# TensorE's order in an attention kernel: near-bias of both pairs of heads moved behind both shifted scores, next to the values

## Chip, cores and metric

The kernel runs on all 8 cores of one Trainium2 chip. Each core computes one of the 8 sequences of the batch; the cores don't talk to each other. The metric is device time in microseconds of the slowest core, lower is better.

## What is computed

One pre-norm transformer layer on `x` of shape (8, 512, 256), float32: attention with 32 heads of 8 dimensions and a relative-position bias that is shared by all heads, then a gated feed-forward layer whose weights are quantised to three values per group of 64.

```python
xn = layernorm(x)
q, k, v = heads(xn @ wq.T), heads(xn @ wk.T), heads(xn @ wv.T)     # 32 heads of 8
scores = q @ k.T / sqrt(8) + rel_bias                              # (32, 512, 512) per sequence
x = x + merge(softmax(scores) @ v) @ wo.T
gate, up = split(layernorm(x) @ ternary(w_gate_up).T)              # 256 -> 2 x 1024
x = x + rms_norm(silu(gate) * up) @ ternary(w_proj).T
```

`ternary(w)` takes, for each 64 weights, the mean of their magnitudes as a scale and rounds weight over scale to -1, 0 or 1.

## The kernel before

A core works in three stages. The first (to about 48 us) normalises x and makes Q, K and V. The third (from about 182 us) is the output projection and the feed-forward layer. The change lies in the second stage, the attention.

**Units.** The 32 heads are 16 pairs (`u` = 0 to 15), and two pairs make a group (`g` = 0 to 7, four heads). Pair A of a group is u = 2g, pair B is u = 2g + 1. A *key tile* is 128 of the 512 keys, `kt` = 0 to 3; "g2k0" below is group 2, key tile 0. Two passes are made over the scores.

**First pass, the row maxima.** For each pair, 8 *tiles* (4 query tiles by 2 heads; `t7.4` is tile 4 of pair 7): TensorE makes 128 queries x 512 keys of scores (`scores`, L858), and VectorE (DVE) adds the bias and takes the maximum of each row (`maxima`, L754). Once a pair's 8 tiles are done, GpSimd (POOL) splits its maxima into three bf16 parts (`split_max`, L731 to L734), TensorE transposes them (`max_T`, L863, `MAX7` for pair 7), ScalarE (ACT) copies them (`copy_max`, L780), and a DMA puts them as rows into the operand of the second pass.

**Second pass.** For each pair and key tile TensorE makes 128 keys x 512 queries of scores for two heads, with far bias and maxima already in the operands (`shifted`, L878, two full-width matmuls), adds the bias near the diagonal (`near`, L887, eight matmuls, each 32 columns wide in the array), ACT takes the exponential of both heads in one instruction (`exponentials`, L808), and TensorE multiplies by V (`values`, L908, recorded as eight matmuls, each 16 columns wide; `V1.3` is group 1, key tile 3). Below, shA and nA are `shifted` and `near` of pair A, shB and nB of pair B.

**What waits for what.** PSUM has 8 banks. Three (0 to 2) are taken in turn by tiles, MAX and HAT (below): a turn waits until the turn three before it was read, by DVE, or by ACT's copy. Banks 3, 4 hold pair A's second-pass scores, banks 5, 6 pair B's, one copy only: `shifted` of a pair waits for the exponential of that pair's key tile before. Bank 7 collects the values. `values` waits for pair B's exponential, and the exponential of pair A waits for the values two key tiles before.

**Weights between.** Eight batches of feed-forward weights are quantised in the shadow of the attention: ACT takes magnitudes and signs (`magnitudes`, L305 and L306), DVE makes scales and thresholds in eight pieces, one behind each tile of one pair (`scales`, L313 to L331), POOL makes the quantised weights in four pieces (`hat`, L715 to L723, three pieces after each `split_max`), TensorE transposes them (`weights_T`, L850, `HAT0` to `HAT5`), and ACT copies them out (`copy_hat`, L795 and L797). Batch b's magnitudes wait until batch b - 2 is finished by POOL (L723).

**The order.** Every engine works its instructions off in the order written. `tensor_order` writes TensorE's: a rate table (`AHEAD`) says how many tiles must have been issued at each half step of the second pass, and MAX and HAT follow at set places among the tiles. ACT goes through the same list: a copy where the list has MAX or HAT, an exponential where it has `near`, a batch of magnitudes ahead of the tiles named in `MAGS_AT`:

```python
for kind, n, i in TENSOR_ORDER:
    if (n, i) in MAGS_AT and kind == "tile":
        d["magnitudes"](act, MAGS_AT[n, i])
    if kind == "near":
        exponentials(n, i)
```

Some key tiles of the list, with the magnitudes (mag) that ACT does there:

```
g2k0: t7.2 shA t7.3 nA mag5 t7.4 shB t7.5 MAX6 nB V1.3
g2k1: t7.6 shA t7.7 nA t8.0 shB t8.1 HAT1 nB V2.0
g2k3: t8.7 shA t9.0 nA t9.1 shB mag6 t9.2 nB V2.2
g3k0: t9.3 HAT2 shA t9.4 nA t9.5 MAX8 shB t9.6 nB V2.3
g4k2: t12.3 shA t12.4 nA t12.5 MAX11 shB t12.6 nB V4.1
g4k3: t12.7 shA t13.0 nA t13.1 shB t13.2 nB V4.2
g5k1: t13.7 HAT4 shA t14.0 nA t14.1 shB t14.2 nB V5.0
g6k1: t15.7 MAX15 shA nA shB nB V6.0
g6k2, g6k3, g7k1 to g7k3: shA nA shB nB, values
g7k0: shA nA V6.3 shB nB
```

Of the kernel before, what the change touches and what calls it, by code (L numbers as in the profile page):

```python
# [15 lines left out]
T = S // P  # L16
C = D // P
GH = 4
NG = H // GH
# [74 lines left out]
def tensor_order():  # L94


    order, position, issued, step = [], 0, 0, 0

    def tiles(n):
        nonlocal position, issued  # L100
        while position < len(TURNS) and (issued < n or TURNS[position][0] != "tile"):
            issued += TURNS[position][0] == "tile"
            order.append(TURNS[position])
            position += 1

    def ahead(step):

        for (step0, n0), (step1, n1) in zip(AHEAD, AHEAD[1:]):
            if step0 <= step < step1:
                return round(n0 + (n1 - n0) * (step - step0) / (step1 - step0))  # L110
        return NP * UNIT

    def shifted(u, kt):
        nonlocal step
        tiles(ahead(step))
        order.append(("shifted", u, kt))
        tiles(ahead(step + 0.5))
        order.append(("near", u, kt))
        step += 1

    for t in range(T):
        order.append(("project_v", t, 0))

    for u, kt in ((0, 0), (0, 1), (1, 0), (1, 1)):
        shifted(u, kt)
    for g in range(NG):
        for kt in range(2 if g == 0 else 0, T):
            before = T * g + kt - 1
            if g == 0:
                order.append(("values", 0, kt - 2))  # L130
            shifted(2 * g, kt)

            early = g == NG - 1 and kt == 0
            if early:
                order.append(("values", before // T, before % T))
            shifted(2 * g + 1, kt)
            if g and not early:
                order.append(("values", before // T, before % T))
        if g == 0:
            order.append(("values", 0, T - 2))  # L140
    return order + [("values", NG - 1, T - 1)]


TENSOR_ORDER = tensor_order()

NEAR_OF = {(u, kt): n for n, (_, u, kt) in enumerate(s for s in TENSOR_ORDER if s[0] == "near")}
# [1172 lines left out]
```

## Time and profile before

| | us |
|---|---|
| median of 3 runs | 229.88 (229.46 to 230.15) |
| profiled execution, device time | 228.8 |
| profiled execution, span of the slowest core (core 2) | 227.0 |
| spans of the other cores | 224.0 to 225.7 |
| TensorE matmul busy | 187.2 (82% of the span) |
| VectorE busy | 154.5 (68%) |
| ScalarE busy | 112.0 (49%) |
| GpSimd busy | 94.0 (41%) |
| granted TensorE clock, mean | 0.900 of 2.4 GHz |

The profile is one execution on the chip, read on its slowest core; times inside it are counted from the start of its span. A granted clock of 1.00 is 2.4 GHz, 0.50 is 1.2 GHz. A matmul's recorded duration reaches past the start of the next, so what one costs is read from start to start.

### The profile page before, as it was taken

To read this page: it belongs to the slowest core of one execution; us is meant where nothing else is said; L and a number is where in the kernel's file an instruction comes from. 1 tells how busy PE (TensorE), PEld (TensorE's weight loads), DVE (VectorE), ACT (ScalarE), POOL (GpSimd) and SP (SyncE) were. 2 spreads that over 40 slices of the span, in tenths; PEclk is the share of its full clock that TensorE was granted. 3 is DMA by queue.
4 is the path that set the end of the run, shared out by engine and by line. 5 is a ranking of instruction groups with operands and counts; after the bars stand their busy time and mean duration, and the time that the engine had idled before them with its cause. 6 is when DMAs were issued, how large, how long until landed. Compare 5 with 4: busy or idle time off the path is not lost.

```text
span 227.0 us, 3989 instructions; the slowest of 8 cores (224.0 to 227.0 us)
## 1 busy us (share of the span) xinstructions
PE 187.2 (82%) x1392; PEld 78.7 (35%) x1392; DVE 154.5 (68%) x440; ACT 112.0 (49%) x173; POOL 94.0 (41%) x147
## 2 busy tenths in 40 slices
PE   2589576459896879989995799999699967999993
PEld 0454411012121223323231133333112234888882
DVE  2857499729599998999899377777800379722321
ACT  3023350012645658868874375857458752353430
POOL 3505006190954979398919486100100002433341
PEclk9999955555599999999999699999679999999999
DMA  6972442942400130040130040100201000000101
GB/s 117 291 57 59 151 142 38 326 161 73 171 1 1 56 113 14 3 149 30 49 121 12 0 150 28 50 24 0 69 5 48 26 1 0 3 0 0 49 1 46
DMA packets 8929, 14.94 MB, mean 66 GB/s; under 512 B 1380, under 2 KB 5581, under 8 KB 8909
## 3 DMA queue, kind: packets, MB, share of 16 engines
q1 hardware_dynamic: 6445, 10.37, 15.7%
q0 software_dynamic: 624, 2.36, 3.5%
q10 hardware_dynamic: 1840, 1.96, 2.9%
q8 instruction: 11, 0.18, 0.3%
q14 instruction: 9, 0.07, 0.1%
HBM read 10.65 MB, written 3.93 MB: 64 GB/s over the span
## 4 chain that ended last, share of the span: by engine, by line
PE 48%; DVE 19%; POOL 9%; DMA 9%; ACT 6%; issue 5%; SPq 3%; ACTq 0%; POOLq 0%; DVEq 0%
DVE ps L754 9%; PE ps L878 9%; PE ps L908 9%; PE ps L858 8%; PE ps L1209 6%; PE ps L1222 5%; PE ps L887 4%; DMA q_op<-max_rows 4%; DMA eyes<-in_eyes 3%; ACT probs L808 2%; DMA k_op<-parts_scr 2%; PE ps L597 2%; SPq L253 2%; POOL w_dif L721 1%; POOL w_big L715 1%
## 5 line engine op out<-in xcount | busy, mean ns | idle before, releaser
L754 DVE CUSTOM_DVE_ANT_0 ps<-ps,toep 128x512 f32<-128x512 f32 x128 | 86.9, 703 | 20.3 <-PE ps L858 19.6
L808 ACT ACTIVATE probs<-ps 128x1024 f32<-128x1024 f32 x64 | 65.0, 1023 | 43.4 <-PE ps L887 43.1
L858 PE MATMUL ps<-k_op,q_op 72*128 72x512 bf16 x128 | 53.8, 439 | 4.5 <-DVE row_max L754 3.8
L878 PE MATMUL ps<-q_op,k_op 123*128 123x512 bf16 x128 | 42.1, 413 | 7.2 <-DMA q_op<-max_rows 5.8
L908 PE MATMUL ps<-probs,v_st 128*16 128x512 f32 x256 | 36.5, 636 | 0.4 <-ACT probs L808 0.4
L858 PEld LDWEIGHTS ps<-k_op,q_op 72*128 72x128 bf16 x128 | 12.6, 101 | 49.2 <-DVE row_max L754 33.4
L887 PE MATMUL ps<-near_t,hot 96*32 96x160 bf16 (+2 forms) x512 | 21.7, 243 | 0.0
L715 POOL TENSOR_TENSOR w_big<-w_big,w_sgn 128x768 bf16<-128x768 bf16 x8 | 13.1, 1642 | 14.9 <-DVE w_big L331 14.9
L754 DVE DVE_READ_ACCUMULATOR2_ANT row_max<- 128x1 f32 x128 | 18.0, 141 | 0.0
L1039 DVE RECIPROCAL sums_T<-sums_T 96x128 f32<-96x128 f32 (+1 forms) x5 | 7.1, 1424 | 15.8 <-DMA sums_T<-ctx_scr 15.8
L878 PEld LDWEIGHTS ps<-q_op,k_op 123*128 123x128 bf16 x128 | 10.3, 100 | 21.2 <-issue 9.6
L887 PEld LDWEIGHTS ps<-near_t,hot 96*32 96x32 bf16 x512 | 8.0, 96 | 27.7 <-issue 27.6
L1081 DVE TENSOR_TENSOR probs<-probs,ps 128x256 f32<-128x256 f32 x16 | 6.7, 420 | 15.3 <-PE ps L1209 13.7
L1209 PE MATMUL ps<-xnT,w_guT 128*128 128x256 f16 x128 | 16.4, 273 | 0.7 <-ACT xnT L1132 0.7
L731 POOL CAST max_parts<-row_max 128x8 bf16<-128x8 f32 x16 | 3.3, 204 | 32.8 <-DVE row_max L754 23.9
L1222 PE MATMUL ps<-w_pT,probs 128*128 128x256 f32 x64 | 16.7, 383 | 0.0
L1008 POOL TENSOR_TENSOR rstd<-var_eps,consts 128x1 f32<-128x1 f32 x4 | 2.4, 605 | 31.5 <-DVE var_eps L1060 31.5
L331 DVE TENSOR_TENSOR w_big<-w_abs,w_edge 128x256 bf16<-128x256 bf16 x24 | 14.5, 603 | 0.0
L1027 POOL TENSOR_TENSOR probs<-probs 128x256 f32<-128x256 f32 x12 | 8.7, 725 | 13.1 <-ACT probs L1150 13.1
L1139 ACT ACTIVATE probs<-ps 128x256 f32<-128x256 f32 x16 | 6.2, 384 | 15.5 <-PE ps L1209 15.5
L1209 PEld LDWEIGHTS ps<-xnT,w_guT 128*128 128x128 bf16 x128 | 12.4, 98 | 3.8 <-ACT xnT L1132 0.8
L721 POOL TENSOR_TENSOR w_dif<-w_big,w_bf 128x768 bf16<-128x768 bf16 x8 | 13.2, 1644 | 0.6
(112 smaller groups left out, 228.8 us busy)
## 6 DMA issues: line engine op xcount, KB each, us to landing
q_op<-parts_scr SPq DMA_DIRECT2D x24, 96.0 KB
k_op<-parts_scr SPq DMA_DIRECT2D x21, 96.0 KB
ctx_scr<-ctx_sb SPq DMA_DIRECT2D x7, 256.0 KB, 2.0
parts_scr<-split SPq DMA_DIRECT2D x3, 384.0 KB, 4.5
w_raw<-in_w_gu ACTq DMA_DIRECT2D x1, 1024.0 KB, 10.3
w_raw<-in_w_gu POOLq DMA_DIRECT2D x1, 1024.0 KB, 8.8
w_raw<-in_w_p POOLq DMA_DIRECT2D x1, 1024.0 KB, 11.0
wqk<-in_wqk_t SPq DMA_DIRECT2D x1, 512.0 KB, 7.0
```

The costliest lines, as they stand in the source:

```text
L331: nc.vector.tensor_tensor(g3(w_big[:, b % 2])[:, groups], g3(w_abs[:, b % 2])[:, groups], col(w_edge[:, groups]), ALU.is_gt).then_inc(d["s ...
L715: chain.link(nc.gpsimd.tensor_tensor(w_big[:, b % 2], w_big[:, b % 2], w_sgn[:, b % 2], ALU.mult))
L721: chain.link(nc.gpsimd.tensor_tensor(w_dif[:], w_big[:, b % 2], w_bf[:, b % 2], ALU.subtract))
L754: nc.vector.tensor_tensor_reduce(out=ps[:, bank, :], in0=ps[:, bank, :], in1=toep[:, P * qt:P * qt + S][:, ::-1], scale=1.0, scalar=-3.0e3 ...
L808: nc.scalar.activation(probs[:, kt % 2, 2 * pair:2 * pair + 2, :], ps[:, bank:bank + 2, :], ACT.Exp).then_inc(exp_done, 1)
L858: nc.tensor.matmul(ps[:, bank_of("tile", u, i), :], q_op[0:QK_ROWS, head, P * qt:P * qt + P], k_op[0:QK_ROWS, head, :], start=True, stop=T ...
L878: last = nc.tensor.matmul(ps[:, SHIFT_BANK + 2 * pair + s, :], k_op[0:ALL_ROWS, head, P * kt:P * kt + P], q_op[0:ALL_ROWS, head, :], start ...
L887: last = nc.tensor.matmul(ps[32 * j:32 * j + 32, SHIFT_BANK + 2 * (u % 2) + s, lo:hi], hot[:], near_t[:, off:off + hi - lo], start=False, ...
L908: last = nc.tensor.matmul(ps[32 * h:32 * h + VW, CTX_BANK, :], v_st[:, kt, GH * g + h, :], probs[:, kt % 2, h, :], start=(kt == 0), stop=( ...
L1027: nc.gpsimd.tensor_tensor(sq_sum, sq_sum, squares[n % 2], ALU.add).then_inc(sq_added, 1)
L1209: last = nc.tensor.matmul(ps[:, banks[n % 2], 0:HALF_S], w_guT[:, i % C, first:first + P], x_T[:, i, cols], start=(i == 0), stop=(i == 2 * ...
L1222: last = nc.tensor.matmul(ps[:, DOWN[half][v], 0:D], hidden_T[n % 3][:, P * v:P * v + P], w_pT[:, j, :], start=(j == 0), stop=(j == NF - 1 ...
```

## The change

For the key tiles of groups 1 to 7, but for g7k0, the near-bias of pair A no longer follows its own shifted scores. Both pairs' shifted scores come first, with the tiles (and MAX and HAT) between as they were, then nA, nB and the values follow without anything between. Group 0 and g7k0 keep their order. So 27 key tiles change, for instance:

```
g2k0 before: t7.2 shA t7.3 nA mag5 t7.4 shB t7.5 MAX6 nB V1.3
g2k0 after:  t7.2 shA t7.3 mag5 t7.4 shB t7.5 MAX6 nA nB V1.3
```

No instruction is added or removed. ACT's list is made from the same order, so its exponential of pair A moves with nA, behind any magnitudes or copies that stood between nA and nB.

```diff
+    def both_shifted(g, kt):
+
+        nonlocal step
+        for pair in range(2):
+            tiles(ahead(step))
+            order.append(("shifted", 2 * g + pair, kt))
+            tiles(ahead(step + 0.5))
+            step += 1
+        order.append(("near", 2 * g, kt))
+        order.append(("near", 2 * g + 1, kt))
+
...
             before = T * g + kt - 1
+            early = g == NG - 1 and kt == 0
             if g == 0:
                 order.append(("values", 0, kt - 2))
-            shifted(2 * g, kt)
-
-            early = g == NG - 1 and kt == 0
-            if early:
-                order.append(("values", before // T, before % T))
-            shifted(2 * g + 1, kt)
-            if g and not early:
+            if early or g == 0:
+                shifted(2 * g, kt)
+                if early:
+                    order.append(("values", before // T, before % T))
+                shifted(2 * g + 1, kt)
+            else:
+                both_shifted(g, kt)
                 order.append(("values", before // T, before % T))
```

## Rows read from the trace of the kernel before

**Rows 1.** Busy time by stretch: us, each engine's busy us, clock, DMA.
```profile
62.35:126.05 63.70, 53.91 (x499) 16.92 (x499) 60.90 (x178) 41.94 (x56) 45.26 (x61) 1.00 0.15 49
126.05:158.79 32.74, 32.51 (x305) 10.46 (x305) 24.06 (x68) 21.60 (x28) 11.65 (x22) 0.95 0.13 44
158.79:182.15 23.36, 20.61 (x202) 4.66 (x199) 6.99 (x9) 15.38 (x18) 0.78 (x4) 0.85 0.11 36
```

**Rows 2.** Chain that ended last, in time: start, us, what.
```profile
103.12 1.71 POOL w_all L723
104.93 0.84 ACT w_abs L305
...
107.32 1.07 ACT w_guT L795 x2
...
110.89 0.68 DVE ps L754
...
118.94 1.65 POOL w_big L715
...
126.05 0.22 PE ps L863
...
181.08 1.03 ACT probs L808
...
182.15 1.10 PE ps L908 x8
```

**Rows 3.** Timeline of TensorE in g4k3: start, us, instruction.
```profile
137.27 0.39 PE L858 MATMUL ps<-k_op,q_op 72*128 72x512 bf16 x1
137.49 0.60 PE L878 MATMUL ps<-q_op,k_op 123*128 123x512 bf16 x2
137.93 0.38 PE L858 MATMUL ps<-k_op,q_op 72*128 72x512 bf16 x1
138.24 0.32 PE L887 MATMUL ps<-near_t,hot 96*32 96x160 bf16 x8
138.49 0.39 PE L858 MATMUL ps<-k_op,q_op 72*128 72x512 bf16 x1
...
139.46 0.32 PE L887 MATMUL ps<-near_t,hot 96*32 96x160 bf16 x8
139.56 1.07 PE L908 MATMUL ps<-probs,v_st 128*16 128x512 f32 x8
140.56 0.39 PE L858 MATMUL ps<-k_op,q_op 72*128 72x512 bf16 x1
```

**Rows 4.** Timeline of ScalarE, with what ended its idle time.
```profile
91.77 1.02 ACT L808 ACTIVATE probs<-ps 128x1024 f32<-128x1024 f32 x1 [1.05 <-PE ps L887]
92.69 0.83 ACT L305 ACTIVATE w_abs<-w_raw 128x768 bf16<-128x768 f32 x1
...
104.00 1.02 ACT L808 ACTIVATE probs<-ps 128x1024 f32<-128x1024 f32 x1 [1.06 <-PE ps L887]
...
106.42 1.00 ACT L808 ACTIVATE probs<-ps 128x1024 f32<-128x1024 f32 x1
...
138.61 1.02 ACT L808 ACTIVATE probs<-ps 128x1024 f32<-128x1024 f32 x1 [1.06 <-PE ps L887]
```

**Rows 5.** Timeline of GpSimd: the last piece of weight batch 3.
```profile
90.70 1.64 POOL L723 TENSOR_TENSOR w_all<-w_bf,w_dif 128x768 bf16<-128x768 bf16 x1
```

**Rows 6.** Timeline of TensorE: two long waits, and shA of g2k1.
```profile
82.84 0.62 PE L850 MATMUL ps<-id_bf,w_all 128*128 128x128 bf16 x8 [1.29 <-DVE row_max L754]
...
93.98 0.60 PE L878 MATMUL ps<-q_op,k_op 123*128 123x512 bf16 x2
...
161.18 0.27 PE L863 MATMUL ps<-id_neg,max_parts 128*24 128x128 bf16 x1 [2.01 <-POOL max_parts L734]
```

**Rows 7.** Busy time by stretch, as rows 1: g6k1 and g6k3.
```profile
161.18:165.80 4.62, 4.62 (x30) 0.88 (x30) 2.69 (x2) 2.30 (x3) 0.00 (x0) 0.50 0.12 35
169.11:171.53 2.42, 2.42 (x32) 0.59 (x29) 0.00 (x0) 1.79 (x3) 0.00 (x0) 1.00 0.00 0
```

## The prediction, made before the change was run

> **What bounds the kernel now.** I read busy time by stretch first, then the chain of work that ended last, then the timelines of TensorE, ScalarE and GpSimd along that chain. The attention after group 0 falls into three stretches [rows 1]. From 62 to 126 us DVE is busy 60.90 of 63.70 us, TensorE only 53.91: DVE, and GpSimd through the chain, set the pace. From 126 to 159 TensorE is busy 32.51 of 32.74: there it is the bound. From 159 to 182 no tiles are left; TensorE is busy 20.61 of 23.36, and 2.01 of what is missing is one wait [rows 6]. The reader is to see in the chain [rows 2] that the first stretch hangs on a chain through three engines: POOL finishes weight batch 4 (103.12 + 1.71), ACT then takes batch 6's magnitudes (104.93), an exponential and HAT2's copies (107.32), TensorE goes on, DVE works from 110.89 on with no break until POOL may start at 118.94, and POOL's pieces let MAX10 start at 126.05. A microsecond gained by TensorE alone before 126 is not on that chain; one lost by ACT is.
>
> **What the change takes away: two switches of the array per key tile.** In a key tile at full clock [rows 3] a full-width tile costs 0.22 us from start to start (137.27 to 137.49), the shifted pair 0.44, but a tile in front of `near` 0.31 (137.93 to 138.24): 0.09 to go over to narrow matmuls. `near` in front of a tile costs 0.25 (138.24 to 138.49), in front of values 0.10 (139.46 to 139.56); I take 0.13 for a moved nA, between the two and near the lower. So before: 0.22 + 0.44 + 0.31 + 0.25 + 0.22 + 0.44 + 0.31 + 1.10 (nB and values) = 3.29, which is 140.56 - 137.27. After: 0.22 + 0.44 + 0.22 + 0.22 + 0.44 + 0.31 + 0.13 + 1.10 = 3.08. The saving is 0.21.
>
> The Trainium skill has the rule behind this ("TensorEngine Tiling (Array Packing)", section Key Properties): a change of tiling mode, not merely of tile, drains the TensorE. By that rule alone, at the price of these rows, 27 key tiles x 0.21 = 5.7 us would go and the kernel would be clearly faster; by the sum below only about a quarter of it reaches the end. That is a rival.
>
> **What it moves: ACT's two exponentials now start back to back.** Before, A's exponential ran under shB. Now it can't start before shB is done. That closes a loop for each pair of PSUM banks: shB, the narrow run, exponential A, exponential B, next shB. Its links: `near` to exponential 0.37 (138.24 to 138.61 [rows 3, 4]); from one exponential to the next ACT instruction 0.92 (91.77 to 92.69 [rows 4]); the last exponential 1.03 and 0.04 to TensorE's next start (181.08 + 1.03 to 182.15 [rows 2]).
> - With tiles: 0.44 (shB) + 0.31 (tile) + 0.37 + 0.92 + 1.03 + 0.04 = 3.11. That is level with TensorE's 3.08, so a plain key tile takes 3.11: gain 0.18.
> - Without tiles: 0.44 + 0.09 + 0.37 + 0.92 + 1.03 + 0.04 = 2.89. Such a key tile takes 2.42 now [rows 7]: a loss of 0.47 each.
>
> **62 to 126 us: +1.9.** TensorE's saving is covered here by DVE's work, worth nothing. But two batches of magnitudes stand between nA and nB and so come ahead of exponential A.
> - mag5, g2k0. Its wait is POOL's batch 3, done at 90.70 + 1.64 = 92.34 [rows 5]. Now exponential A goes first (91.77) and the magnitudes wait for no one. After: magnitudes from about 92.45 (a lag of 0.10, as 103.12 + 1.71 to 104.93), 1.49 long (104.93 to 106.42 [rows 2, 4]), MAX6's copy, estimated 0.14, then exponential A from 94.08 to 95.10. shA of g2k1, now at 93.98 [rows 6], waits until 95.15: 1.17 late, and behind it t7.7, for which DVE, with one tile in hand, runs dry. Bounds: 0 if DVE's queue hides all of it, 1.17 if none; I take 0.9, as DVE is the bound. POOL's batch 4 hangs on that DVE work, so it is done 0.9 later.
> - mag6, g2k3. Its wait is that batch 4. Before: exponential A at 104.00, magnitudes at 104.93, B at 106.42, HAT2's copies 107.32 to 108.39. After: both exponentials stand behind the magnitudes, one pitch of 0.92 more in front of the copies, which free the bank of MAX8, which stands before shB. Then nA comes in front of the next tile (0.13). DVE's start at 110.89 moves by 0.9 + 0.92 + 0.13 = 1.95. Bounds: 0 to 2.2.
> - From there DVE's pieces and POOL's run as before; MAX10, now at 126.05, comes 1.9 later (mag7 already stands ahead of nA). What was hidden under the wait for MAX10, nA of g4k0, now comes behind it.
>
> **126 to 159 us: -0.2.** Nine places to count: nA of g4k0 behind the wait at the lower clock, +0.2; g4k1 -0.2; g4k2 +0.28, as MAX11 waits for POOL in the same way and nA again moves behind that wait; g4k3 -0.18; g5k1 +0.28, as ACT must copy the context, then HAT4, behind two exponentials, and t14.2 takes HAT4's bank; g5k0, g5k2, g5k3, g6k0 about -0.14 each (a MAX or HAT and its bank take part of 0.18). Sum -0.2; bounds -1.5 (0.18 x 8) and +0.6.
>
> **159 to 182 us: +2.3.** The wait for MAX15 stays. g6k1 and g6k2 run mostly at half clock, where TensorE needs 4.42 (4.62 less MAX15's 0.20 [rows 7]) and ACT's loop doesn't bind; they gain 0.24 together. g6k3's shB then waits for exponential B until 169.86. V6.3 follows one loop later, 172.75; g7k0, in its old order, puts shB behind it (1.02), 173.77; from there 0.53 + 0.37 + 1.03 + 0.04 to shB of g7k1, 175.74; then three loops of 2.89, 178.63, 181.52 and, for V7.3, 184.41. It starts at 182.15 now [rows 2]: +2.26. Bounds: 1.8 (the two slow key tiles gain more) and 3.0. What follows, to the end of the span, has no changed instruction; it moves as a whole.
>
> **Sum.** 1.95 - 0.2 + 2.25 = +4.0, on the profiled execution 228.8 + 4.0 = 232.8. The median of the runs shown is 1.1 above that execution, so 233.9.
>
> The DMA queues carry the same transfers. SP's next rows of maxima stand behind the store of the context, whose copy is late with the rest; they are issued key tiles ahead of use, and I count nothing; without that cover each would add what it is late.
>
> **Rivals.**
> 1. Faster: the narrow run is all that counts, the exponentials keep up. For it: 0.21 is really there in each key tile. It needs exponential A to be done before TensorE wants the banks again, and decides where the loop (2.89, 3.11) is shorter than TensorE's order; in rows it is longer without tiles. Price -0.21 x 27 = -5.7, 224.2.
> 2. The tail only: DVE's and POOL's slack hide the late exponentials of g2k0 and g2k3, MAX10 stays at 126.05. For it: DVE's 2.8 us of idle time in that stretch [rows 1]. Against it: the chain has ACT on it at 104.93. Then -0.2 + 2.25 = +2.05, 231.9; with 8 full gains of 0.18, 230.7.
> 3. The clock falls. A wait of 2.01 was followed by 0.50 [rows 6, 7], one of 1.29 in the other stretch by none (1.00 over that stretch) [rows 1, 6]. The new waits are near 1.2 (g2k1) and 1.0 (before MAX8), and 0.5 per loop in the tail. A fall in the tail makes a key tile some 4.2 (4.42 less 0.26) instead of 2.89: three of them +3.8, 237.7.
> 4. Gain and loss cancel: rival 2 with half the tail's loss, within 0.3% of 229.9.
>
> **Chances.** The forecast 0.55 (its own range 232.3 to 235.3), rival 2 0.22, rival 3 0.10, rival 1 0.07, rival 4 0.06. 0.3%, 0.7 us, is about what a measurement of this kernel can tell from no change. Faster 0.07, same 0.06, slower 0.87. The range takes in the forecast and rival 2 and the nearer part of rival 3: 230.6 to 236.3.
>
> **What would show it.** In the changed kernel's timeline: nA, nB and values start 0.13 and 0.10 apart; plain key tiles take 3.1; in g6k3 and g7k1 to g7k3 shB starts 0.04 after the end of exponential B, 2.89 apart; magnitudes 5 and 6 stand ahead of both exponentials; MAX10 starts near 128. I am wrong if MAX10 stays at 126 (rival 2), if V7.3 starts less than 1 us later after t15.7 than now (rival 1), or if clocks of 0.50 stand at new places (rival 3).

## The result, and the profile after

The changed kernel takes 234.4 us (median of 4 runs, 233.63 to 235.25), beside 230.0 us (229.46 to 230.62) for the kernel before in the same comparison. The ratio is 1.019, with a 95% interval of 1.015 to 1.024: slower by 4.4 us. The profiled execution took 233.63 us, 4.8 more than the one of before. Its slowest core is core 1, with a span of 231.8. The profiles of two experiments below (the magnitudes earlier in the kernel before, and the six key tiles) are of executions more than 1.5% longer than the fastest of the same kernel, so only stretches are read from them, no time.

Line numbers after are those of before plus 12. The first fence is the changed kernel by stretch, core 1, columns as in [rows 1]. The first three lines are the same three stretches as there, cut at the same instructions (MAX10, the last score tile t15.7, V7.3); the next three are shorter pieces, and the last line is one of core 0, which the last section needs.

```profile
62.40:129.96 67.56, 55.61 (x488) 17.64 (x486) 59.37 (x174) 40.17 (x54) 45.06 (x60) 0.90 0.15 46
129.96:163.63 33.67, 32.38 (x312) 11.03 (x313) 23.61 (x68) 21.56 (x28) 11.65 (x22) 0.93 0.13 43
163.63:186.99 23.36, 17.72 (x202) 4.62 (x199) 8.19 (x10) 16.05 (x19) 0.78 (x4) 1.00 0.11 36
...
110.00:115.00 5.00, 4.65 (x33) 1.45 (x34) 2.03 (x7) 2.97 (x5) 4.42 (x4) 0.66 0.00 0
130.00:134.30 4.30, 4.30 (x29) 1.10 (x30) 1.04 (x3) 2.47 (x4) 1.40 (x1) 0.50 0.00 0
142.23:145.34 3.11, 3.11 (x36) 1.02 (x33) 2.69 (x8) 1.93 (x3) 2.54 (x6) 1.00 0.09 32
...
109.00:114.00 5.00, 5.00 (x54) 1.55 (x42) 4.18 (x14) 4.24 (x5) 3.72 (x6) 1.00 0.20 69
```

Against [rows 1] the first stretch grew by 3.86 (63.70 to 67.56), the second by 0.93 (32.74 to 33.67), and the tail not at all (23.36 both times). But the tail (the third stretch) of before ran at a clock of 0.85 and this one at 1.00: TensorE is busy 17.72 instead of 20.61 and yet the tail is no shorter. The time went into waiting.

ScalarE's timeline of the changed kernel, core 1 (start, us, instruction, idle time before it and what ended it), answers to [rows 4]:

```profile
92.57 0.84 ACT L317 ACTIVATE w_abs<-w_raw 128x768 bf16<-128x768 f32 x1 [1.23 <-POOL w_all L735]
...
94.20 1.91 ACT L820 ACTIVATE probs<-ps 128x1024 f32<-128x1024 f32 x2
...
105.93 0.84 ACT L317 ACTIVATE w_abs<-w_raw 128x768 bf16<-128x768 f32 x1 [1.08 <-POOL w_all L735]
...
107.41 1.92 ACT L820 ACTIVATE probs<-ps 128x1024 f32<-128x1024 f32 x2
109.22 1.07 ACT L807 COPY w_guT<-ps 128x512 bf16<-128x512 bf16 x2
...
179.19 1.94 ACT L820 ACTIVATE probs<-ps 128x1024 f32<-128x1024 f32 x2 [0.96 <-PE ps L899]
182.09 1.94 ACT L820 ACTIVATE probs<-ps 128x1024 f32<-128x1024 f32 x2 [0.96 <-PE ps L899]
```

Both batches of magnitudes now stand in front of a pair of exponentials, which are recorded together ("x2"). In the second case HAT2's copies stand behind all of it: 109.22 is 3.29 after the magnitudes began, where [rows 2] has 2.39 (104.93 to 107.32). In the tail ACT waits 0.96 per key tile, works 1.94, and the period is 2.90 (179.19 to 182.09).

TensorE's timeline of the same core, same columns, shows the other side:

```profile
95.26 0.60 PE L890 MATMUL ps<-q_op,k_op 123*128 123x512 bf16 x2 [1.12 <-ACT probs L820]
...
108.56 0.59 PE L890 MATMUL ps<-q_op,k_op 123*128 123x512 bf16 x2 [0.47 <-ACT probs L820]
...
110.35 0.23 PE L875 MATMUL ps<-id_neg,max_parts 128*24 128x128 bf16 x1 [0.76 <-ACT w_guT L807]
...
129.96 0.27 PE L875 MATMUL ps<-id_neg,max_parts 128*24 128x128 bf16 x1 [4.32 <-POOL max_parts L746]
...
131.54 0.61 PE L899 MATMUL ps<-near_t,hot 96*32 96x96 bf16 x14
...
133.91 0.61 PE L870 MATMUL ps<-k_op,q_op 72*128 72x512 bf16 x1
...
142.23 0.39 PE L870 MATMUL ps<-k_op,q_op 72*128 72x512 bf16 x1
142.45 0.60 PE L890 MATMUL ps<-q_op,k_op 123*128 123x512 bf16 x2
142.89 0.59 PE L870 MATMUL ps<-k_op,q_op 72*128 72x512 bf16 x2
143.34 0.60 PE L890 MATMUL ps<-q_op,k_op 123*128 123x512 bf16 x2
143.78 0.38 PE L870 MATMUL ps<-k_op,q_op 72*128 72x512 bf16 x1
144.09 0.40 PE L899 MATMUL ps<-near_t,hot 96*32 96x160 bf16 x14
144.28 0.59 PE L920 MATMUL ps<-probs,v_st 128*16 128x512 f32 x1
...
145.34 0.39 PE L870 MATMUL ps<-k_op,q_op 72*128 72x512 bf16 x1
...
166.03 0.22 PE L875 MATMUL ps<-id_neg,max_parts 128*24 128x128 bf16 x1 [2.01 <-POOL max_parts L746]
...
181.18 0.61 PE L890 MATMUL ps<-q_op,k_op 123*128 123x512 bf16 x2 [0.31 <-ACT probs L820]
...
184.09 0.60 PE L890 MATMUL ps<-q_op,k_op 123*128 123x512 bf16 x2 [0.31 <-ACT probs L820]
...
186.99 1.05 PE L920 MATMUL ps<-probs,v_st 128*16 128x512 f32 x8 [1.05 <-ACT probs L820]
```

From 142.23 to 145.34 is g4k3, the key tile of [rows 3]: one run of narrow matmuls instead of two, and 3.11 instead of 3.29. That is what the change set out to do, and it does it. At 95.26, 108.56 and 110.35 stand waits for ACT (1.12, 0.47 and 0.76) that are longer than what a key tile saves, and in the tail pair B's shifted scores (181.18, 184.09) wait for pair B's exponential in each key tile.

**One core is not enough here.** The eight cores run the same program and differ in their start-up and in where their clock falls. Cut at fixed instructions, though, the same stretch repeats from core to core, mostly to a few hundredths of a microsecond where the clock agrees. So the table gives medians over the eight cores of a profiled execution, lowest and highest in brackets. MAX5 to MAX10 is from start to start, the tail from t15.7 to V7.3, and the last column from t15.7 to the end of the span.

| | MAX5 to MAX10 | MAX10 to t15.7 | tail | t15.7 to end |
|---|---|---|---|---|
| before | 40.08 (40.07–40.21) | 32.73 (32.69–33.39) | 21.93 (20.47–23.38) | 68.08 (65.33–68.37) |
| after | 42.39 (42.39–44.11) | 33.67 (33.60–33.68) | 24.30 (23.36–24.40) | 69.14 (68.17–69.21) |
| difference | +2.31 | +0.94 | +2.37 | +1.06 |

The three stretches behind MAX5 give 2.31 + 0.94 + 1.06 = +4.3; the medians of the runs differ by 4.4. The second stretch has two groups of cores in the kernel before: five take 32.7, and cores 0, 1 and 5 take 33.4. On those three the clock was already at 0.50 when MAX10 started, as it was on all eight cores of the changed kernel. Between cores with the same clock there, the second stretch grew by 0.29; the other 0.65 of its 0.94 is the clock. TensorE of the kernel before, core 2, behind MAX10; then the stretch in which core 2 still has the full clock, and the whole g4k0 from MAX10 on for core 0 of before and core 1 of after:

```profile
126.05 0.22 PE L863 MATMUL ps<-id_neg,max_parts 128*24 128x128 bf16 x1 [3.74 <-POOL max_parts L734]
...
127.00 0.46 PE L887 MATMUL ps<-near_t,hot 96*32 96x96 bf16 x8
...
129.09 0.61 PE L858 MATMUL ps<-k_op,q_op 72*128 72x512 bf16 x1
...
126.05:126.85 0.80, 0.80 (x4) 0.27 (x4) 0.00 (x0) 0.26 (x1) 0.80 (x1) 1.00 0.00 0
...
123.91:127.61 3.70, 3.70 (x21) 0.77 (x21) 1.03 (x3) 1.28 (x2) 1.45 (x1) 0.50 0.00 0
...
129.96:133.91 3.95, 3.95 (x29) 1.02 (x29) 1.04 (x3) 2.12 (x3) 1.44 (x1) 0.50 0.00 0
```

The tail needs the clock beside it. By stretch, t15.7 to V7.3, in the kernel before on cores 5, 0 and 1, and then V7.3 to the end on core 3:

```profile
159.47:179.94 20.47, 17.73 (x202) 4.42 (x198) 7.09 (x9) 15.18 (x18) 0.78 (x4) 1.00 0.12 41
...
157.30:179.25 21.95, 19.21 (x202) 4.62 (x199) 7.17 (x9) 15.26 (x18) 0.78 (x4) 0.92 0.11 38
...
157.24:180.56 23.32, 20.58 (x202) 4.66 (x198) 6.90 (x8) 15.39 (x18) 0.78 (x4) 0.85 0.11 36
...
178.40:224.50 46.10, 39.62 (x260) 31.24 (x260) 20.66 (x62) 16.74 (x46) 13.53 (x20) 0.95 0.04 12
```

The kernel before has one core with a tail at full clock (20.47), four at 0.92 and three at 0.85. The changed kernel has two at full clock (23.36, the third line of the first fence) and six at 0.93 (24.30 to 24.40). So at equal full clock the new order costs 23.36 - 20.47 = 2.89 in the tail. To the end of the span the difference of the medians is only 1.06, since three cores of before also ran slower behind V7.3 (46.0 to 46.3 instead of 44.8), and none of after did.

### The profile page after: what moved, and what is told of

Read it like the earlier page. It is cut to its first block, busy times and chain, and to the rows that moved or that the text cites. A ratio compares the mean times of both kernels' runs of the same rounds, so it can differ in the third digit from the quotient of the medians.

```text
span 231.8 us, 3989 instructions; the slowest of 8 cores (227.3 to 231.8 us)
## 1 busy us (share of the span) xinstructions
PE 186.1 (80%) x1392; PEld 80.1 (35%) x1392; DVE 154.2 (67%) x440; ACT 111.1 (48%) x173; POOL 94.7 (41%) x147
## 3 DMA queue, kind: packets, MB, share of 16 engines
HBM read 10.65 MB, written 3.93 MB: 63 GB/s over the span
## 4 chain that ended last, share of the span: by engine, by line
PE 45%; DVE 12%; POOL 11%; ACT 11%; DMA 8%; issue 7%; SPq 2%; ACTq 0%; POOLq 0%; DVEq 0%
PE ps L890 9%; PE ps L870 9%; PE ps L920 7%; ACT probs L820 7%; PE ps L1221 6%; PE ps L1234 5%; DVE ps L766 5%; PE ps L899 4%; DMA q_op<-max_rows 3%; DMA eyes<-in_eyes 3%; POOL w_big L727 2%; DMA k_op<-parts_scr 2%; POOL w_big L729 2%; POOL w_dif L733 2%; PE ps L609 2%
## 5 line engine op out<-in xcount | busy, mean ns | idle before, releaser
L820 ACT ACTIVATE probs<-ps 128x1024 f32<-128x1024 f32 x64 | 62.4, 1021 | 42.9 <-PE ps L899 42.8
L870 PE MATMUL ps<-k_op,q_op 72*128 72x512 bf16 x128 | 51.6, 448 | 4.6 <-DVE row_max L766 3.8
L920 PE MATMUL ps<-probs,v_st 128*16 128x512 f32 x256 | 38.0, 649 | 1.1 <-ACT probs L820 1.1
L890 PEld LDWEIGHTS ps<-q_op,k_op 123*128 123x128 bf16 x128 | 9.2, 101 | 28.7 <-ACT probs L820 14.1
L899 PE MATMUL ps<-near_t,hot 96*32 96x160 bf16 (+2 forms) x512 | 17.0, 244 | 0.0
L899 PEld LDWEIGHTS ps<-near_t,hot 96*32 96x32 bf16 x512 | 8.6, 98 | 15.6 <-issue 15.5
L343 DVE TENSOR_TENSOR w_big<-w_abs,w_edge 128x256 bf16<-128x256 bf16 x24 | 13.4, 558 | 0.0
```

Source lines behind the costliest of these rows:

```text
L343: nc.vector.tensor_tensor(g3(w_big[:, b % 2])[:, groups], g3(w_abs[:, b % 2])[:, groups], col(w_edge[:, groups]), ALU.is_gt).then_inc(d["s ...
L820: nc.scalar.activation(probs[:, kt % 2, 2 * pair:2 * pair + 2, :], ps[:, bank:bank + 2, :], ACT.Exp).then_inc(exp_done, 1)
L870: nc.tensor.matmul(ps[:, bank_of("tile", u, i), :], q_op[0:QK_ROWS, head, P * qt:P * qt + P], k_op[0:QK_ROWS, head, :], start=True, stop=T ...
L890: last = nc.tensor.matmul(ps[:, SHIFT_BANK + 2 * pair + s, :], k_op[0:ALL_ROWS, head, P * kt:P * kt + P], q_op[0:ALL_ROWS, head, :], start ...
L899: last = nc.tensor.matmul(ps[32 * j:32 * j + 32, SHIFT_BANK + 2 * (u % 2) + s, lo:hi], hot[:], near_t[:, off:off + hi - lo], start=False, ...
L920: last = nc.tensor.matmul(ps[32 * h:32 * h + VW, CTX_BANK, :], v_st[:, kt, GH * g + h, :], probs[:, kt % 2, h, :], start=(kt == 0), stop=( ...
```

## The experiments

The theory: near-bias of pair A gained 0.18 per plain key tile (one without MAX or HAT) where TensorE is the bound, and lost more in three places where it made ACT late: the magnitudes of g2k0 and of g2k3, which came ahead of exponentials they used to follow, and the tail, where the loop through both exponentials is longer than TensorE's order. The rivals: all of the loss is the tail; or all of it is the clock.

**The tail put back.** The change, but with the old order in the key tiles that have no score tiles between:

```diff
-            if early or g == 0:
+            if early or g == 0 or step >= 50:
...
+            if g and not early:
                 order.append(("values", before // T, before % T))
```

The second edit keeps the values in place for key tiles in the old order; it stands in each edit of this condition below, and is not printed again.

> The change, but the six key tiles without score tiles (g6k1 to g6k3, g7k1 to g7k3) keep their old order. Theory (the loop of the two exponentials sets these key tiles at 2.89 us against 2.42): the stretch from the last tile to V7.3, 23.4 to 24.4 us on the cores of the changed kernel, goes back to what the cores of the kernel before show, 20.5 without a fall of the clock to 23.4 with a long one; the median comes to 231.5 to 233.4, say 232.4. Rival (the tail costs nothing, as the slowest core of the two profiles has 23.36 in both, and all the loss lies ahead of the last tile): 234.4.

Measured: 231.61 us (10 runs), ratio to before 1.006 [1.002, 1.010]. Stretches: 43.84 (42.43–44.03), 33.67, tail 20.48, t15.7 to end 66.07. The tail is back to the full-clock value of before, and 2.8 of the 4.4 us are back. What stays is in the stretches ahead; five cores, three more than in the changed kernel, ran at a lower clock behind MAX8 and took 43.8 or more there.

**Batches 5 and 6 of the magnitudes placed later.** The change, with two entries of `MAGS_AT` moved so that ACT does them behind the exponentials:

```diff
-... (7, 4): 5, (9, 2): 6, ...
+... (7, 6): 5, (9, 3): 6, ...
```

> The change, with batches 5 and 6 of the magnitudes moved on by a few tiles, behind both exponentials of g2k0 and g2k3. Theory (ACT's order is what delays MAX10): from MAX5 to MAX10 42.4 us becomes about 40.1 as before, 232.1 in all, and no core shows the clock falling near 110 us. Rival (TensorE's order itself, nA behind the waits for MAX7, MAX8 and MAX10, delays it): 42 us stays, 234.

Measured: 234.13, 1.017 [1.009, 1.025]; MAX5 to MAX10 41.53 (41.50–43.15). Both numbers miss: 0.86 of the 2.31 came back, not all, and on three cores the clock still fell behind MAX8. By steps, MAX6 to MAX7 took 8.15 (9.14 in the changed kernel, 8.01 before), so batch 5 is explained; MAX7 to MAX8 took 8.81 (8.71 and 7.80), so nothing of batch 6 came back. ScalarE's timeline of this kernel, core 0, says why:

```profile
107.02 1.94 ACT L820 ACTIVATE probs<-ps 128x1024 f32<-128x1024 f32 x2 [1.18 <-PE ps L899]
108.84 0.84 ACT L317 ACTIVATE w_abs<-w_raw 128x768 bf16<-128x768 f32 x1
...
110.31 1.07 ACT L807 COPY w_guT<-ps 128x512 bf16<-128x512 bf16 x2
```

The magnitudes went from ahead of both exponentials to between them and HAT2's copies. For the copies that is the same: they still have two exponentials and the magnitudes in front.

**Both together**, the two edits above:

> The change with both edits: old order in the key tiles without score tiles, magnitudes 5 and 6 behind both exponentials. Theory (these are the two large losses and they add): 230.2, between 229.5 and 231, no clear difference from the kernel before. Rival (a third loss, or the two don't add): above 231.

Measured: 230.84, 1.003 [0.999, 1.007], in the range expected. But MAX5 to MAX10 is 41.52, not the 40.1 of before, for the reason just given; tail 22.01 (20.47–22.01), to the end 66.79. The change with its two costs partly undone can't be told from the kernel before.

**Batch 6 placed one tile further.** The changed kernel, so that HAT2's copies come ahead of the magnitudes:

```diff
-... (7, 4): 5, (9, 2): 6, ...
+... (7, 6): 5, (9, 4): 6, ...
```

> The change, with batch 5 of the magnitudes behind both exponentials of g2k0 and batch 6 moved on further, behind HAT2's copies in g3k0. Theory (what was left after the first move is HAT2's bank, held until ACT has done both exponentials, the magnitudes and the copies): from MAX7 to MAX8 8.8 us becomes 7.9 as in the kernel before, from MAX5 to MAX10 41.5 becomes 40.6, and no core shows the wait and the fall of the clock near MAX8. Rival (TensorE's order alone costs that microsecond): 8.8 stays.

Its ScalarE timeline, core 5:

```profile
106.53 1.94 ACT L820 ACTIVATE probs<-ps 128x1024 f32<-128x1024 f32 x2 [1.18 <-PE ps L899]
108.62 1.07 ACT L807 COPY w_guT<-ps 128x512 bf16<-128x512 bf16 x2 [0.15 <-PE ps L862]
109.58 0.86 ACT L317 ACTIVATE w_abs<-w_raw 128x768 bf16<-128x768 f32 x1
```

Measured, one run: MAX5 to MAX10 40.45 (40.44–40.46), MAX7 to MAX8 7.62, and no core at a lower clock behind MAX8. 1.94 of the 2.31 are back, by two entries of ACT's list alone, with TensorE's new order in place, and as expected. So 1.94 of the loss between MAX5 and MAX10 is where the magnitudes stand in ACT's order. The other 0.37 was not tried: MAX8 to MAX9 takes 7.11 here and 6.88 before, MAX9 to MAX10 10.92 and 10.73. The time was 231.31, beside 228.78 for the kernel before on that chip: the tail is still the new one.

**ACT's order alone, from the other side.** The kernel before, TensorE's order untouched, with the magnitudes placed earlier, ahead of the exponentials:

```diff
-... (7, 4): 5, (9, 2): 6, ...
+... (7, 3): 5, (9, 0): 6, ...
```

> The kernel before, TensorE's order untouched; only ACT takes magnitudes 5 and 6 ahead of pair A's exponential (a tile or two earlier), as the change makes it do. Theory: MAX5 to MAX10 goes from 40.1 to about 42, 231.8 in all. Rival (the magnitudes are innocent, TensorE's new order is needed for the loss): 230.0, and 40.1 from MAX5 to MAX10.

ScalarE's timeline of this kernel, core 3:

```profile
104.43 0.84 ACT L305 ACTIVATE w_abs<-w_raw 128x768 bf16<-128x768 f32 x1 [1.93 <-POOL w_all L723]
...
105.91 1.92 ACT L808 ACTIVATE probs<-ps 128x1024 f32<-128x1024 f32 x2
107.72 1.07 ACT L795 COPY w_guT<-ps 128x512 bf16<-128x512 bf16 x2
```

The pattern of the changed kernel stands here too: magnitudes, both exponentials, copies, 3.29 from first to last start. MAX5 to MAX10 is 41.66 (41.62–41.77): 1.58 of the 2.31 without moving a single matmul. The time, however, was 230.5, 1.002 [0.998, 1.007], where 231.8 was expected. A cost of 1.58 would be a ratio of 1.0069, just outside the interval. Why the end moved less than the stretch was not settled. In the one profile of this kernel five of eight cores keep the full clock over the tail, where the kernel before has one, and t15.7 to the end is 66.48 instead of 68.08. That would offset the 1.58, but one execution doesn't show it.

**The tail alone.** The order before, with the new one only where no score tiles are left:

```diff
-            if early or g == 0:
+            if early or g == 0 or step < 50:
...
```

> The kernel before, with the new order in the six key tiles without score tiles alone (g6k1 to g6k3, g7k1 to g7k3). Theory (the loop of two exponentials): nothing moves up to the last tile (40.1 us from MAX5 to MAX10, 32.7 to 33.4 from there to the last tile); from the last tile to V7.3 23.4 us where the clock stays up and 24.3 where it falls, against 20.5 and 21.9 to 23.4 before; some +2 us, 232. Rival (the tail is a wash): 230.

Measured: 231.89 (before there 230.53), 1.005 [0.999, 1.011]. Stretches 40.08, 32.80, tail 24.37, to the end 69.20. The tail's cost appears whole where the tail alone is changed, and the two stretches ahead are those of before. In time it is +1.4, where some +2 was expected, and the interval does not exclude zero: the old tail's cost swings with the clock, as the stretches by core showed.

**The middle alone.** New order only in g4k1 to g6k0, where TensorE is the bound:

```diff
-            if early or g == 0:
+            if early or g == 0 or not 34 <= step < 50:
...
```

> The kernel before, with the new order in the eight key tiles g4k1 to g6k0 alone, where TensorE is the bound and score tiles are left. Theory: plain key tiles gain 0.18 us each, but g4k2 loses as nA moves behind the wait for MAX11 and g5k1 as HAT4's bank comes late; from MAX10 to the last tile 32.3 to 33.3 us against 32.7 to 33.4, in all 229.7. Rival (the two array switches saved are the whole effect here): 8 x 0.2 = 1.6 us less, 31.1 to 31.8, in all 228.4.

Measured: 229.26, 0.996 [0.990, 1.002]; MAX10 to t15.7 33.39 (32.71–33.41), nothing gained on 32.73 (32.69–33.39): the medians differ because five cores, not three, had the clock down when MAX10 started, and within either group the two kernels differ by 0.02. From g4k3 on the new order gains 0.12 (21.40 instead of 21.52), and g4k1 and g4k2 together lose 0.14 (8.32 instead of 8.18). The rival, that the saved switches add up once the losses elsewhere are gone, is not borne out.

**One exponential shorter.** The changed kernel, where from g6k1 on pair B's exponential takes one of its two heads and leaves the other head's probabilities at older values:

```diff
+            heads = 1 if pair and T * g + kt > T * (NG - 2) else 2
-            nc.scalar.activation(probs[:, kt % 2, 2 * pair:2 * pair + 2, :],
+            nc.scalar.activation(probs[:, kt % 2, 2 * pair:2 * pair + heads, :],
...
```

> The change, but from g6k1 on pair B's exponential takes one head instead of two (the other head's probabilities keep older values), so ACT's instruction is some 0.4 us shorter; TensorE's work and order are those of the change. Theory (the loop through both exponentials sets the key tiles without score tiles): the loop goes from 2.89 to about 2.45, and from the last tile to V7.3 23.4 becomes about 20.9 where the clock stays up. Rival (TensorE's own run or the waits for the array set it): 23.4 stays.

TensorE of this kernel, core 0, in the tail (its lines are one further):

```profile
179.53 1.09 PE L891 MATMUL ps<-q_op,k_op 123*128 123x512 bf16 x4
180.56 0.46 PE L900 MATMUL ps<-near_t,hot 96*32 96x160 bf16 x16
...
182.01 1.09 PE L891 MATMUL ps<-q_op,k_op 123*128 123x512 bf16 x4
```

And ScalarE of it:

```profile
180.93 1.51 ACT L821 ACTIVATE probs<-ps 128x1024 f32<-128x1024 f32 x2 [0.96 <-PE ps L900]
```

The pair of exponentials is 1.51 instead of 1.94, and the period 2.48 (179.53 to 182.01) instead of 2.90: 0.43 less on ACT is 0.42 less per key tile. The tail is 20.62 at full clock and 22.0 otherwise, beside 23.36 and 24.3. TensorE and ACT take turns here, and what ACT saves the tail saves. The one run took 231.59, beside 228.78.

**POOL's pieces dealt otherwise.** In the kernel before, MAX10's split stands on POOL behind three pieces of weights, of which the first has to wait for its scales and starts at 118.94. So the split starts at 124.82, and MAX10 waits 3.74 for it (its line stands above, at 126.05):

```profile
124.82 0.27 POOL L731 CAST max_parts<-row_max 128x8 bf16<-128x8 f32 x1
```

This kernel keeps TensorE's order of before and only deals the 32 pieces so that none stand ahead of that split:

```diff
-POOL_PIECES = 3
+POOL_PIECES = (0, 3, 3, 2, 4, 4, 0, 4, 4, 0, 4, 4, 0, 0, 0, 0)
...
-            for _ in range(POOL_PIECES if u else 0):
+            for _ in range(POOL_PIECES[u]):
```

> The kernel before, TensorE's order untouched; GpSimd's weight pieces are dealt out 3, 3, 2, 4, 4, 0, 4, 4, 0, 4, 4 behind the splits of pairs 1 to 11 instead of 3 each, so that no split of maxima stands behind a piece that waits for scales of its own pair. Theory (up to MAX10 the pace is set by DVE and GpSimd in a chain, not by TensorE): MAX10 no longer waits 3.7 us, from MAX5 to MAX10 some 36 to 37 us instead of 40.1, no fall of the clock there, in all about 225. Rival (GpSimd's wait covers a wait for DVE that then shows): 229 or more.

POOL and then TensorE of this kernel, core 4:

```profile
120.99 0.26 POOL L731 CAST max_parts<-row_max 128x8 bf16<-128x8 f32 x1 [4.14 <-DVE row_max L754]
...
122.02 1.65 POOL L715 TENSOR_TENSOR w_big<-w_big,w_sgn 128x768 bf16<-128x768 bf16 x1
```

```profile
124.74 0.23 PE L863 MATMUL ps<-id_neg,max_parts 128*24 128x128 bf16 x1
```

POOL now waits for the maxima, not the maxima for POOL; the weights come behind. MAX10 starts without a wait. MAX5 to MAX10 is 36.98 (36.97–37.01), 3.10 less than before, and the time 225.39, 0.978 [0.969, 0.988]. Run again on another chip it gave 226.0, 0.987 [0.981, 0.993]. Both intervals lie below 1: this version is faster than the kernel before.

> The kernel before with GpSimd's pieces in the new dealing again, on the same chip as the one with six key tiles changed, to be compared with it. Theory: 225.4, 36.98 us from MAX5 to MAX10. Rival (its gain was that chip's or that hour's): 228 or more.

**The change on top of that dealing.**

> The change, with GpSimd's pieces dealt out in the same new way. Theory: the tail's loop (+1 to +2.9 us) and the magnitudes ahead of exponential A in g2k0 and g2k3 (+1 to +2) stay, the saving in plain key tiles gives back under 1: about 228.5, some 3 us above the kernel before with the same dealing. Rival (with GpSimd out of the way TensorE is the bound and the saved array switches win): level with that kernel or below, 225 or less.

Measured: 229.03, where the dealing alone has 225.39 on the same chip. MAX5 to MAX10 is 37.70, so only 0.72 of ACT's lateness is left to see; MAX10 to t15.7 is 34.84 (33.24–34.90), with the dealing alone 33.34 (33.33–34.98); in both, some cores lie near 33.3 and the others near 34.9. The tail is 24.25, to the end 69.04 against 66.04. The cost of the tail stays whole, and the change stays slower by 3.6.

**The change only in six key tiles of the middle, with the dealing.** New order in g4k1, g4k3, g5k0, g5k2, g5k3 and g6k0:

```diff
-            if early or g == 0:
+            if early or g == 0 or step not in (34, 38, 40, 44, 46, 48):
...
```

> The kernel before with GpSimd's pieces in the new dealing, and the new order in six key tiles alone (g4k1, g4k3, g5k0, g5k2, g5k3, g6k0), where TensorE is the bound, score tiles are left and nA comes behind no wait. Theory: 0.04 to 0.35 us less in each, some 0.5 less from MAX10 to the last tile than the 33.34 of the same dealing without it, the tail as before: 224.9. Rival (the saving is swallowed by the wait for MAX15 or by ACT): 33.3 stays.

Measured: 225.71, 0.987 [0.980, 0.993], beside the dealing alone with 226.0 in the same runs. All eight cores agree on MAX10 to t15.7: 33.17 to 33.20, where the dealing alone has 33.34 on six cores. That is 0.15 of the 0.5 expected, and no difference in time that these runs can show. Five of the six key tiles gain 0.45 together, g4k3 alone 0.22 (3.08). But g4k1 takes 0.13 more, and g5k1, which keeps the old order here, 0.17 more (3.93 instead of 3.76), right behind a key tile whose exponentials ACT does back to back.

## Why the prediction was right or wrong, point by point

**The saving per key tile** came as worked out: 3.11 for a plain key tile, 0.18 less, and 3.08 where the key tile ahead keeps the old order (g4k3 of the last experiment), the two lengths that the prediction had with and without ACT's loop. The Trainium skill's rule ("TensorEngine Tiling (Array Packing)", Key Properties: a change of tiling mode drains the TensorE) agrees with the trace as far as it goes: nA, nB and values follow one another from 144.09, one change of width is gone, and 0.18 with it. Rival 1, that nothing else counts, was 10 us off.

**The 1.95 us from 62 to 126** had the right mechanism: +2.31 from MAX5 to MAX10 on six cores, less 0.17 gained ahead of MAX5 (on core 1, +3.86 over the whole stretch and +4.03 from MAX5 on), so about 2.1. By steps: batch 5 was priced 0.9 and cost 1.13 (MAX6 to MAX7, 8.01 to 9.14), batch 6 was priced 0.92 and cost 0.91 (7.80 to 8.71). The 0.9 for batch 5 was a guess between 0 and 1.17, and the truth lay near the upper end: DVE's one tile in hand hid almost nothing. The experiments bear out the cause for 1.94 of the 2.31. Rival 2, that MAX10 stays at 126, fell.

**The -0.2 us from 126 to 159** was wrong in sign: +0.94. Most of the miss is in g4k0, the first key tile, which I put at +0.2 for nA behind the wait for MAX10. From MAX10 on it took 3.95 on core 1 of the changed kernel and 3.04 on core 2 of before. nA is 0.28 of that: from the first narrow matmul to the next tile it is 2.37 (131.54 to 133.91), where before it is 2.09 (127.00 to 129.09). The other 0.63 lies ahead of it, in MAX10, shB and the tile behind it, which run at a clock of 0.50 on core 1, while core 2 of before kept 1.00 for the first 0.80 of them. Core 0 of before, at 0.50 from the start of MAX10 on, took 3.70. So nA came about as priced, and the step that failed is that the half clock was taken to reach as far in both orders. Why the clock was down when MAX10 started on eight cores instead of three isn't shown; the wait ahead of it is longer, 4.20 to 4.32 instead of 3.74 to 3.85.

The other eight key tiles came to about nothing together, where -0.4 was predicted. g4k1 and g4k2 cost +0.14 together where +0.08 was predicted, g5k1 +0.31 for +0.28, and the plain g4k3 was exact (3.11). The four key tiles priced at -0.14 each gave -0.04 to -0.10, 0.33 less than their sum. The kernel with the middle alone gained nothing either. That the copies late behind two exponentials ate the rest of the 0.18 fits their place in the order, and the longer g5k1 of the last experiment, but wasn't tried by itself.

**The +2.25 us of the tail** had the right mechanism and the loop's right length (2.90 measured for 2.89); the shorter exponential shows that the loop sets the pace. As a term of the sum it holds for the medians over the cores (+2.37) and, with +2.89, for a core at full clock. Set against the profiled execution, where it was worked out, it was +0.00: core 2 of before had lost 2.9 to a clock of 0.50, and core 1 of after had not. I took the half clock of g6k1 and g6k2 as given in both orders. It is not: three of eight cores of before had 0.85 over the tail, none of after. And "it moves as a whole", said of what follows V7.3, failed too: by the end of the span only 1.06 of the medians' 2.37 is left, as three cores of before ran slower there.

**The clock**, given a chance of 0.10, fell in part, at a new place, one of the prediction's own signs of being wrong. Waits of 0.17, 0.47 and 0.76 around MAX8 were followed by a lower clock on cores 1 and 7 alone (0.66 from 110 to 115 on core 1), and there MAX8 to MAX9 took 8.5 instead of 6.98. The slowest core was one of the two. So its +4.8 is +4.03 from MAX5 to MAX10, 1.6 of it clock, +0.93 from there to t15.7, and nothing from there on (68.17 now, 68.21 before), less 0.1 ahead of MAX5.

**The total**, 233.9 predicted and 234.4 measured, is thus closer than its terms, and that is luck: by the medians over the cores the middle was too low by 1.1, and the tail gave the end 1.06 instead of 2.25. The second miss is clock, and so is 0.65 of the first. On the slowest core, what the tail gained from the clock was lost to the clock ahead of it.

**Left open:** why the old order in the tail loses its clock on seven cores of before but on few cores of some of the kernels above (20.48 in the median with the tail put back); why the clock ahead of MAX10 fell on all cores of the changed kernel; and why the earlier magnitudes alone cost 1.58 in their stretch and only 0.5 at the end. One pattern is on record: in the changed kernel, with the tail put back and with the shorter exponential, the cores whose clock fell behind MAX8 (two, five and three) are just those that kept 1.00 over the tail. It doesn't hold where the magnitudes were moved: with batch 6 one tile further, all eight cores kept 1.00 there without such a fall.

## What to carry to other kernels

Before moving one engine's instruction, write down what a second engine does from the same list: here TensorE gained at best 0.18 us per key tile, and ACT's exponential, which moved with it, came behind 1.5 us of other work in two places. Where a buffer has one copy, add up the loop through both engines (0.44 + 0.09 + 0.37 + 0.92 + 1.03 + 0.04) and compare it with the order's own length (2.42) before making two consumers run back to back. And look at who ends the longest wait: the wait of 3.74 before MAX10 in the kernel before was POOL's order, and dealing its pieces otherwise gave 3.1 us in that stretch, more than any order of TensorE tried here.

## What the runs showed of the hardware

The clock after a wait is not the same from core to core. The same 2.01 us wait for MAX15 was followed by a fall on seven cores of before and on six of after, and by 1.00 on the others, each time in one execution of one program. The three shorter waits around MAX8 were followed by a fall on two cores of eight; core 0 of the changed kernel, behind the same waits (0.76 ahead of MAX8 at 107.78), kept the clock: 1.00 from 109 to 114, where core 1 has 0.66 from 110 to 115 (first fence).

Start-up scatters more than the change costs: over all kernels here the cores reach MAX5 between 81.6 and 88.8 us, and MAX4 to MAX5 alone took 6.2 us on some cores of the changed kernel and 8.9 on others. The stretches behind it repeat to a few hundredths, so a change of one or two us is seen there first, and in the time only over many runs.
